# Graph layer with FFN: the first 17 tiles gathered before the table is complete, keys ordered by block, row and lane, and a rebuilt end

## What was changed

1. Keys hold, from the top, the block (6 bits), the table row (17 bits) and the lane in the block (7 bits); before, the target node (13 bits) stood above the row. The tiles of a block thus gather its rows in rising order.
2. The keys are turned before the last three blocks are projected; the first 17 tiles are gathered as soon as the table blocks that they can name are stored. The other gathers wait for all stores, as before. The last three blocks of the table are filled ahead of time by six copies of 1 MB.
3. The first forward pass sums 26 tiles before it works on the ranks and waits for the backward weights.
4. The forward sums are folded by 49 instructions with fixed addresses in place of 7 rounds of a loop.
5. The FFN layers of the last two blocks write banks of their own and stand behind and between other work; Newton steps of the layer norm of a late block take 2 instructions in place of 4.
6. Every second block of the output is stored by ScalarE's queue.

```diff
@@ keys (VectorE, once for each direction)
-    SENTINEL = TOP | (NB << 24) | PAD_ROW
+    SENTINEL = TOP | (NB << 24) | (PAD_ROW << LANE_OF_BLOCK)
-                link(v.tensor_scalar(work_i[0][0:EP, 0:EC], ends_i[d][0:EP, :], ROW_BITS, TOP,
+                if d == 0:
+                    link(v.tensor_scalar(typ_i[0:EP, :], typ_i[0:EP, :], LANE_OF_BLOCK, None, ALU.logical_shift_left))
+                key_d = skeys_i[0:EP, d, 0:EC]
+                link(v.tensor_scalar(work_i[0][0:EP, 0:EC], ends_i[d][0:EP, :], ROW_BITS, 63 << 24,
+                                     ALU.logical_shift_left, ALU.bitwise_and),
+                     v.tensor_scalar(work_i[1][0:EP, 0:EC], ends_i[1 - d][0:EP, :], 4 + LANE_OF_BLOCK, TOP,
                                      ALU.logical_shift_left, ALU.bitwise_or),
-                     v.tensor_scalar(work_i[1][0:EP, 0:EC], ends_i[1 - d][0:EP, :], 4, None, ALU.logical_shift_left))
+                     v.tensor_scalar(key_d, ends_i[d][0:EP, :], P - 1, None, ALU.bitwise_and))
...
@@ stores (SyncE)
+            def fill(n):
+                at = (NB - 3) * 2 * PIECE + n * PIECE
+                sp.dma_start(table_f[at:at + PIECE, :], table_f[n * PIECE:(n + 1) * PIECE, :]).then_inc(S["filled"], 16)
+            for n in range(6):
+                store_block(table_f, 3 + n, 3 + n, load=lambda a: fill(n) if a == 1 else None)
...
@@ gathers (GpSimd)
+            pool.wait_ge(S["first_rows"], 1)
+            pool.sem_inc(S["gather_go"], 1)
+            needed = pool.value_load(blk_i[0:1, 0, HALF + 1:HALF + 2], min_val=16, max_val=16 * NB)
+            for a in range(2):
+                pool.wait_ge(stored[a], needed)
+            gather(table_f, 0, False, halves=(0,))
             for a in range(2):
                 pool.wait_ge(stored[a], NB * 16)
-            with pool.Fori(0, PASSES - 1) as i:
+            gather(table_f, 0, False, halves=(1,))
+            with pool.Fori(1, PASSES - 1) as i:
@@ VectorE, before the first pass
-            for n in range(2 * ROW_EARLY):
+            for n in range(2 * EARLY_FIRST):
                 row_half(n, skeys[:, 1, :])
...
-            for half in range(2):
-                stage_half(0, half, 5 * half)
-
-            dve.wait_ge(S["turned"], NB + 1)
+            stage_half(0, 0, 0)
...
+            dve.sem_inc(S["first_rows"], 1)
+            stage_half(0, 1, 5)
+            for n in range(2 * EARLY_FIRST, 2 * ROW_EARLY):
+                row_half(n, skeys[:, 1, :])
+
+            dve.wait_ge(S["turned"], HELD_AT + LANE // D + 1)
@@ the fold (VectorE)
-            with dve.Fori(0, NB // CHUNK) as c:
-                fold_sums(c)
-                end_steps()
-                v.tensor_copy(padn[:, 3:4], iota_f[:, 0:1]).then_inc(S["folded"], 1)
-
+            for b in range(NB):
+                v.scalar_tensor_tensor(out=h[:, b, :], in0=acc[:, b, 0:D], scalar=inv[:, b:b + 1], in1=h[:, b, :],
+                                       op0=ALU.mult, op1=ALU.add).then_inc(S["folded"], 1)
@@ TensorE
             for q in range(4):
                 turn_keys(0, skeys[:, 0, :], q, bank[q])
-            project(NB - 1, (NB - 1) % 2)
+            for n in range(NB - 3, NB):
+                project(n, n % 2)
...
-            with pe.Fori(0, SORTED // 2) as j:
+            forward_pass(0, NB % 2, True, 1, ahead=FIRST_SUMS, after=send_ranks)
+            forward_pass(1, (1 + NB) % 2, True)
+            with pe.Fori(1, SORTED // 2) as j:
...
+            for m in range(HC):
+                hidden(NB - 2, m)
+            pe.wait_ge(S["added"], 2 * PASSES * TILES + 4)
+            for m in range(HC):
+                second(NB - 2, m)
             turn_late(NB - 1)
             router(NB - 1)
-            for m in range(HC):
-                hidden(NB - 1, m)
-            count_round(0)
+            for n in range(2):
+                count_round(n)
+                for m in range(HC // 2):
+                    hidden(NB - 1, HC // 2 * n + m)
+            count_round(2)
             for m in range(HC):
                 second(NB - 1, m)
-            for n in range(1, 9):
+            for n in range(3, 9):
                 count_round(n)
@@ output (ScalarE; SyncE keeps the even blocks)
+            with act.Fori(0, (NB - 1) // 2) as i:
+                act.wait_ge(S["fin_ready"], 2 * i + 3)
+                act.dma_start(out[bass.ds(i * 2 * P + P, P), :], h[:, bass.ds(2 * i + 1, 1), :].rearrange("p a d -> p (a d)")).then_inc(out_done[1], 16)
```

More of the change, by code:

```diff
@@ L20 @@
 ROW_BITS = 17
+LANE_OF_BLOCK = 7
 LANE_BITS = 11
@@ L62, in gnn_ffn_kernel @@
     ROW_EARLY = 20
+    EARLY_FIRST = 15
     ROW_PASSES = 10
@@ L322, in _ @@
             store_block(table_f, 2, 2, load_small)
-            with sp.Fori(3, NB) as i:
+            PIECE = R * P // 2
+            def fill(n):
[3 more added lines that the diff above has]
+                store_block(table_f, 3 + n, 3 + n, load=lambda a: fill(n) if a == 1 else None)
+            with sp.Fori(9, NB - 3) as i:
+                store_block(table_f, i, i)
+            sp.wait_ge(S["filled"], 6 * 16)
+            with sp.Fori(NB - 3, NB) as i:
                 store_block(table_f, i, i)
@@ L351, in _ @@
             with sp.Fori(0, (NB - 1) // 2) as i:
-                for a in range(2):
-                    sp.wait_ge(S["fin_ready"], 2 * i + a + 2)
-                    sp.dma_start(out[bass.ds(i * 2 * P + a * P, P), :], h[:, bass.ds(2 * i + a, 1), :].rearrange("p a d -> p (a d)")).then_inc(out_done[a], 16)
+                sp.wait_ge(S["fin_ready"], 2 * i + 2)
+                sp.dma_start(out[bass.ds(i * 2 * P, P), :], h[:, bass.ds(2 * i, 1), :].rearrange("p a d -> p (a d)")).then_inc(out_done[0], 16)
             sp.wait_ge(S["fin_ready"], NB + 1)
@@ L379, in _, with gather @@
             g.memset(grow[:, :, D:D + 1], 1.0).then_inc(S["pool_const"], 1)
-            def gather(table, i, backward, first=False, tiles=TILES):
-                for half in range(2):
+            def gather(table, i, backward, first=False, tiles=TILES, halves=(0, 1)):
+                for half in halves:
                     for t in range(min(HALF, tiles - half * HALF)):
@@ L454, in one_hots, with project_out @@
                 a_.activation(both, both, ACT.Relu, scale=-1.0, bias=1.0).then_inc(S["onehots_ready"], 1)
-            def project_out(n, following, odd, i=None, slot=None):
+            def project_out(n, following, odd, i=None, slot=None, between=None):
                 if following is not None:
@@ L468, in project_out @@
                     a_.activation(stage[:, half, at:at + 512], pj[k % 2][:, :], ACT.Copy).then_inc(S["proj_out"], 1)
+                    if between is not None:
+                        between(k)
                     if i is not None and k == 4 and following is not None:
@@ L489, in _, with first_one_hots @@
             act.wait_ge(S["stats_ready"], 3)
-            project_pairs(AHEAD - 2, NB - 1, 0)
+            project_pairs(AHEAD - 2, NB - 3, 0)
+            project_out(NB - 3, NB - 2, 0)
+            def first_one_hots(k):
+                if k == 0:
+                    act.wait_ge(S["half_ready"], 1)
+                for n in range(3 * k, min(3 * k + 3, HALF)):
+                    a_.activation(onehot[:, 0, n, :], iota_f[:, :], ACT.Abs, bias=loc_f[:, 0, n:n + 1]).then_inc(S["hot_parts"], 1)
+                if k == 6:
+                    act.wait_ge(S["hot_parts"], HALF)
+                    both = onehot[:, 0, :, :].rearrange("p s n -> p (s n)")
+                    a_.activation(both, both, ACT.Relu, scale=-1.0, bias=1.0).then_inc(S["onehots_ready"], 1)
+            project_out(NB - 2, NB - 1, 1, between=first_one_hots)
             project_out(NB - 1, 0, (NB - 1) % 2)
-            for half in range(2):
-                one_hots(0, half)
+            one_hots(0, 1)
             project_pairs(0, RING, NB)
@@ L889, in stage_half @@
                 v.tensor_tensor(loc_f[:, half, 0:HALF], pad_f[:, half, 0:HALF], loc_i[:, half, 0:HALF], ALU.subtract).then_inc(S["half_ready"], 1)
-            for half in range(2):
-                stage_half(0, half, 5 * half)
-            dve.wait_ge(S["turned"], NB + 1)
+            stage_half(0, 0, 0)
+            link(v.tensor_scalar(blk_i[0:1, 0, HALF:HALF + 1], keys[0:1, HALF:HALF + 1], 11 + LANE_OF_BLOCK, (64 << 6) - 1,
+                                 ALU.logical_shift_right, ALU.bitwise_and))
+            link(v.tensor_scalar(blk_i[0:1, 0, HALF:HALF + 1], blk_i[0:1, 0, HALF:HALF + 1], float(NB - 1), 1.0, ALU.min, ALU.add))
+            link(v.tensor_scalar(blk_i[0:1, 0, HALF + 1:HALF + 2], blk_i[0:1, 0, HALF:HALF + 1], 16.0, None, ALU.mult))
+            dve.sem_inc(S["first_rows"], 1)
[3 more added lines that the diff above has]
+            dve.wait_ge(S["turned"], HELD_AT + LANE // D + 1)
             bufs, pieces = [held[:, 1, :], held[:, 2, :]], 4
@@ L952, in prepare_ranks, with rank_blocks @@
                 dve.sem_inc(S["rank_ready"], 1)
+            def rank_blocks():
```

(50 more changed lines are left out.)

62 lines of the change are left out of this document (35 added, 27 removed).

## What the kernel has to compute

```python
def typed_pass(feat, W, bias, src_idx, dst_idx, etypes, norm_per_edge, n):
    proj = einsum('ni,rio->rno', feat, W)              # 16 tables of n x 256
    m = (proj[etypes, src_idx] + bias) * norm_per_edge[:, None]
    return segment_sum(m, dst_idx, num_segments=n)

def gnn(feat, ...):                                    # feat = layernorm(x)
    fwd = typed_pass(feat, Wf, forward_bias, src, dst, etypes, inv_degree(dst)[dst], n)
    bwd = typed_pass(feat, Wb, backward_bias, dst, src, etypes, inv_degree(src)[src], n)
    s = feat @ loop_weight
    return s + s + self_bias + fwd + bwd

def ffn(z, ...):                                       # z = layernorm(x), hidden size 1024
    weights = z @ wr + br
    sel_idx = top_k(weights, n // 2)[1][:n // 2 - 1]   # chosen rows
    y = gelu(z[sel_idx] @ w1 + b1) @ w2 + b2
    return zeros_like(z).at[sel_idx].set(y * weights[sel_idx]) + z

x = x + gnn(layernorm(x)); x = x + ffn(layernorm(x))
```

## Where the time went without the edit

| | before |
|---|---|
| time, median of 3 runs | 5056.6 us (5054.5 to 5058.2) |
| the profiled execution: its own time / its span | 5059.7 us / 5058.0 us |
| busy: TensorE, VectorE, ScalarE, GpSimd | 82%, 61%, 44%, 63% |
| mean granted TensorE clock | 0.88 |
| sort of the first direction complete | 643 us |
| first gather issued | 732.4 us |
| forward sums folded | 2877 to 2902 us |
| last tile summed | 4963 us |
| last loop, VectorE | 5014 to 5034 us |

### Profiler output for the unedited kernel

One profiled execution on the slowest core, in us unless ns is written; L12 is line 12 of the kernel. 1 busy time (PEld: TensorE's weight loads), 2 busy tenths in 40 slices (PEclk: granted clock), 3 DMA queues, 4 the chain that ended last, 5 costly groups with the idle time before them and its releaser, 6 DMA issues.

```text
span 5058.0 us, 74006 instructions
## 1 busy us (share of the span) xinstructions
PE 4172.0 (82%) x13090; PEld 2328.8 (46%) x13090; DVE 3087.9 (61%) x8565; ACT 2249.5 (44%) x5149; POOL 3187.1 (63%) x3338
## 2 busy tenths in 40 slices
PE   8999988777777877878887688888888888888883
PEld 4444435444444444444444355555555555555552
DVE  7999967665666666777543455555545455554555
ACT  3444444444444444435444444444444444444440
POOL 0000017777777777777777777777777777777771
PEclk9999999999999999999999787777777777777775
DMA  6333344444444454445554633333333333333333
GB/s 202 152 152 151 149 169 152 152 152 154 152 145 153 158 158 157 150 157 159 170 166 152 150 99 104 105 105 105 105 105 105 105 105 105 105 105 105 105 104 70
DMA packets 222251, 676.74 MB, mean 134 GB/s; under 512 B 59461, under 2 KB 90243, under 8 KB 197050
## 3 DMA queue, kind: packets, MB, share of 16 engines
q0 software_dynamic: 159264, 435.11, 30.9%
q1 hardware_dynamic: 62874, 240.59, 12.2%
HBM read 460.93 MB, written 214.54 MB: 134 GB/s over the span
## 4 chain that ended last, share of the span: by engine, by line
PE 39%; DMA 23%; POOL 17%; issue 10%; DVE 7%; DVEq 2%; POOLq 1%; ACT 1%; SPq 0%; ACTq 0%
PE bank L1282 17%; PE bank L1341 16%; POOL g_mem L397 14%; DMA g_mem<-table_f,rows_i 13%; DMA stage<-table_b,rows_i 4%; DMA g_mem<-table_b,rows_i 4%; DVE acc_mem L921 3%; POOL stage L397 3%; PE bank L1415 2%; PE bank L1408 2%; DMA w_mem<-table_b,rows_i 1%; DVE h_mem L725 1%; DVEq L911 1%; ACT oh_mem L451 0%; DVEq L921 0%
## 5 line engine op out<-in xcount | busy, mean ns | idle before, releaser
L921 DVE TENSOR_TENSOR acc_mem<-bank,acc_mem 128x257 f32 x3318 | 1410.8, 425 | 1764.5 <-PE bank L1341 1266.3
L1341 PE MATMUL bank<-g_mem,oh_mem 128*128 128x257 f32 x4984 | 1879.1, 486 | 610.0 <-DMA g_mem<-table_f,rows_i 309.1
L397 POOL DMA_INDIRECT g_mem<-table_f,rows_i x1659 | 1610.4, 971 | 1146.4 <-issue 891.1
L1341 PEld LDWEIGHTS bank<-g_mem,oh_mem 128*128 128x128 f32 x4984 | 956.1, 224 | 1635.1 <-DVE acc_mem L921 766.0
L1282 PE MATMUL bank<-w_mem,xts 128*128 128x512 f32 x3136 | 1450.1, 602 | 8.6 <-ACT stage L468 8.1
L451 ACT ACTIVATE oh_mem<-iota_f,loc_f 128x128 f32<-128x128 f32 x3332 | 993.2, 388 | 592.0 <-DVE loc_f L889 592.0
L468 ACT ACTIVATE stage<-bank 128x512 f32<-128x512 f32 x784 | 461.6, 594 | 1290.3 <-PE bank L1282 1277.8
L397 POOL DMA_INDIRECT g_mem<-table_b,rows_i x833 | 790.8, 949 | 261.5 <-issue 181.9
L1282 PEld LDWEIGHTS bank<-w_mem,xts 128*128 128x128 f32 x3136 | 597.0, 194 | 576.1 <-issue 543.6
L397 POOL DMA_INDIRECT stage<-table_b,rows_i x730 | 692.6, 949 | 222.4 <-issue 153.5
L1341 PE MATMUL bank<-stage,oh_mem 128*128 128x257 f32 x1460 | 467.9, 419 | 95.5 <-DMA stage<-table_b,rows_i 50.0
(11 more groups left out here) (231 smaller groups left out, 1891.3 us busy)
## 6 DMA issues: line engine op xcount, KB each, us to landing
table_f<-stage SPq DMA_DIRECT2D x98, 1024.0 KB, 3.9
table_b<-stage SPq DMA_DIRECT2D x98, 1024.0 KB, 4.4
g_mem<-table_f,rows_i POOLq DMA_INDIRECT x1659, 2.8
g_mem<-table_b,rows_i POOLq DMA_INDIRECT x833, 2.7
stage<-table_b,rows_i POOLq DMA_INDIRECT x730, 2.8
out<-h_mem SPq DMA_DIRECT2D x48, 128.0 KB, 1.7
w_mem<-in_wf SPq DMA_DIRECT2D x4, 1024.0 KB, 9.8
w_mem<-in_wb SPq DMA_DIRECT2D x2, 2048.0 KB, 13.7
```

The lines of the kernel that those rows point to most:

```text
L397: g.indirect_dma_start(rows[:, s, 0:D], None, table, bass.IndirectOffsetOnAxis(rows_i[:, half, t:t + 1], 0)).then_inc(done, 16)
L921: v.tensor_tensor(to, ring[t % 4][:, 0:D + 1], to, ALU.add).then_inc(S["added"], count)
L1341: te.matmul(ring[t % 4][:, 0:D + 1], onehot[:, half, s, :], rows[:, at, :], start=True, stop=True).then_inc(S["mm_done"], count)
```

## A guess before measuring

The prediction took GpSimd's indirect gathers, about 1.25 us a tile, to pace the kernel. Front 21, fold 4, layers 5 and stores 18, less 2 for copies and keys, made 46 us: 5011 us, range 4995 to 5028 us.

## On the chip

The edit hardly moved the run time (-0.41%).

| | before | changed |
|---|---|---|
| time, median of 6 runs each | 5056.5 us (5054.5 to 5058.2) | 5037.2 us (5035.2 to 5039.7) |
| ratio, with its 95% interval | | 0.9959 (0.9949 to 0.9968) |
| the profiled execution: its own time / its span | 5059.7 / 5058.0 us | 5037.5 / 5035.4 us |
| first gather issued | 732.4 us | 697.3 us |
| forward sums folded | 2877.2 to 2902.0 us | 2867.2 to 2886.7 us |

The change is faster by 19.3 us, and the forecast was 46 us. The page of the changed kernel shows little of that: busy times, the chain and the groups are close to those of before.

What follows compares the result with a forecast made beforehand.

Steps and rivals of the forecast that it cites:

- the allowance for the longer keys: Under the projection before the first gathers: the copies and the longer keys were allowed a cost of 2 us.
- The forecast had 18 us here: Output stores at the end: two queues should nearly keep up with VectorE, gaining 18 us.
- 17 x 1.25 = 21 us: Front: 17 tiles gathered before the last table store, tile 17 at about the same time as before; 21 us gained.
- The sums of 26 tiles no longer wait for the backward weights, so slots come free in time: First forward pass: sums ahead of the backward weights free slots for gathers in time; no separate size given.
- They should go at their busy time ... 4 us gained: Fold between directions: 49 operations with fixed addresses at 0.41 us each, 20 us instead of 24.8 us; 4 us gained.
- About 5 us gained of the 10 us of two layers that stood ahead of the counting rounds: Behind the last tile: layers of 6.2 and 3.6 us move between the counting rounds; about 5 us gained.
- A shift of this chain should reach the end: GpSimd's gathers through the passes: other work fits beneath them almost wholly, so an earlier start should reach the end.
- The way to a slower kernel: All 3222 gathers: close addresses might cost 0.03 us each, 97 us, giving 5108 us; slower had chance 0.05.
- the 13 gathers in 20 us: Padding tiles reading one row: taken as 1.54 us a gather at DMA share 0.99, support for the slower case.

## Afterwards

### Why the prediction was wrong

The forecast was 5011 us, 46 us less than before; measured were 5037.2 us, 19.3 us less, outside the range of 4995 to 5028 us. The direction was right. Two of its steps failed. The slots for gathered rows did not come free in time in the first pass, which cost 10.7 us of the start that had been won. And the fold in one run, which was to gain 4 us, held a gather of GpSimd for 16.3 us and lost 4.8 us. A third, the allowance for the longer keys, was 2 us too small. With the first pass rearranged, a product of the histogram moved out of the keys' way and the fold broken into groups of seven, the kernel took 5013.2 us, where on the same chip the kernel before took 5056.1 us and the changed kernel 5037.4 us. That is 24.2 us less than the changed kernel, where 27 us were missing. These are medians; the profiled executions of the two differ by 14.6 us, as the one with the three edits was the slowest of its five.

Below, the lead is how much earlier the changed kernel starts the same gather than the kernel before; gathers are numbered from 0.

**The gain is mostly the end.** 17.0 of the 22.6 us between the two spans lie behind the start of the last loop: 49 stores issued by one queue took 38.8 us, by two queues 21.7 us. No run took the second queue away alone. The forecast had 18 us here.

**"17 x 1.25 = 21 us" at the front, less 2 us.** The step was that 17 tiles are gathered before the table is complete and the 18th at the same time as before. The 17 early gathers were made, from 697.3 to 719.8 us. But gather 17 went at 736.4 us instead of 732.4 us, a cost of 4 us, twice the 2 us allowed. The 2 us were allowed for copies and keys under the projection; the 4 us came from the keys: three more passes of VectorE over 1650 elements make its next step begin at 120.6 us instead of 116.9 us, and a small product of the edge histogram, which TensorE computes between the projections, waits 2.4 us for it. TensorE then takes 3.3 us, at a granted clock of 0.50, for four matmuls that take 1.9 us at the full clock, and the last store of the table landed at 735.6 us instead of 731.1 us. With that product placed two banks later the wait was gone and gather 17 went at 731.5 us, although the six copies of 1 MB that fill the end of the table were still made.

**"The sums of 26 tiles no longer wait for the backward weights, so slots come free in time".** This step failed, and it is the largest miss. The lead fell from 18.4 us at gather 34 to 7.7 us at gather 51. The forecast took the backward weights as the only thing that held TensorE before, and did not count what stands between the 26 sums and the projection: the sums go at VectorE's pace, 0.97 us each (731.3 to 756.6 us), since its sort steps lie between its adds, then 7.3 us for the ranks. So the projection of the first pass began at 763.9 us instead of 753.8 us, although the weights were there 8 us earlier (issued at 736.3 us, landed 19.2 us later). Behind each bank only one tile was left to sum, so a slot came free every 2.15 us where GpSimd issues a gather every 1.25 us. The next pass began at 788.7 us, as before (788.8 us). With 18 tiles summed ahead and two behind each bank the projection began at 753.9 us, the next pass at 779.1 us, and the lead at gather 51 was 17.1 us.

**"They should go at their busy time ... 4 us gained" at the fold.** The fold took 19.5 us instead of 24.8 us, as forecast, and the lead fell by 4.8 us across it: GpSimd was held in one gather for 16.3 us until 0.8 us behind the fold's end. VectorE's own row was right; what its gaps gave to the engine beside it was not asked. With a wait after every seventh operation and nothing else changed, no gather lasted over 1.3 us, and the lead rose by 5.0 us. Between lost and gained lie some 10 us. As a loop again the fold took 24.2 us and the lead kept its place. In four traces with the unbroken run the lead fell by 3.1 to 4.8 us.

The Trainium skill, "SBUF — State Buffer", section "Who interferes with whom", states that VectorE and GpSimd share a pair of SBUF ports, and that a VectorE instruction with two SBUF inputs contends with a GpSimd instruction that reads SBUF; the section "SBUF: two separate sides" says that one of them then waits until the other's instruction is over. Each fold operation has two inputs from SBUF and each gather reads its row numbers there, so the page fits the held gather in kind. The first of these sections also reports a two-input VectorE operation that did not stall a DMA issued from GpSimd; here the gather was held. The trace differs in length too: a fold operation lasts 0.48 us, the gather was held across some 40 of them, and where the run was broken after seven no gather lasted over 1.3 us. The measurement decides; that the port is the means is argued, not shown.

**About 5 us gained of the 10 us of two layers that stood ahead of the counting rounds.** Measured were 3.2 us between the last gather (a lead of 2.4 us) and the last loop (5.6 us), and only 1.2 us of them lie behind the last sum. That sum was added at 4966.0 us before, not at 4963 us as the table ahead of the change says, and at 4961.6 us in the changed kernel; the 2.0 us ahead of it belong in part to half a second layer (1.7 us) that no longer stands between the last sums. Behind it the two layers of the second-last block now hold TensorE to 4970.2 us, and a half hidden layer of 3.6 us and a second layer of 3.55 us still stand ahead of a round in the chain.

**"A shift of this chain should reach the end".** In this trace it nearly did: from gather 51 the lead moved by 1 us over 1600 gathers of the forward passes, and in the backward passes it fell by 1.4 us. It does not hold in every trace. The same kernel lost 2.5 us in the forward passes when it ran again, and the two kernels with the histogram's product placed later lost 6.5 and 7.5 us there and 4.5 and 3.7 us in the backward passes, mostly since their median gather took 949 ns in place of 946 ns. Why stays open.

**The way to a slower kernel, a tile's rows close together in the table.** It did not happen: 1630 gathers in 2100 us of forward passes against 1637, at the same DMA share. Its price also rested on a misread row: the 13 gathers in 20 us, read as 1.54 us each, were issued 1.25 us apart, and then GpSimd had nothing to gather for 8.5 us. What the padding tiles do cost is DMA time, a share of 0.99 for the bytes that take 0.50 elsewhere, and the last forward gather of the kernel before landed 18.3 us after its issue.

### What to carry to other kernels

An early start is worth what is left of it after the first buffers are full: follow the lead of the same instruction through both traces, and look in the first round for work that was put between the freeing of slots, here a rank step and a single sum behind each projection. Where an engine's work is packed without gaps, look at what the engine beside it issues in that time; a wait after every seventh operation cost 0.7 us of VectorE's time here (20.2 in place of 19.5 us) and gave back 10. And when one product waits a little longer, the clock that TensorE loses counts as well as the wait.

### What the runs showed of the hardware

An indirect gather of GpSimd that starts inside an unbroken run of VectorE operations with two SBUF inputs can be held until the run ends. It was seen in all four traces with the fold of 49 operations in one run: the gather lasted 16.32, 13.95, 14.74 and 13.95 us and ended 0.8 us behind the run each time, though it began 4.0 to 6.4 us into it; the gathers before it in the run took 0.95 to 1.3 us. In the traces of the fold in groups of seven (2.8 us) or as a loop, none lasted over 1.3 us. Why the first few gathers of a run pass and a later one does not stays open.

Gathers whose 128 rows lie in rising order in a narrow part of the table are as cheap as rows from all over it (a DMA share of 0.49 against 0.50 at 155 GB/s), while padding tiles that name one row 128 times take a share of 0.99 at 149 to 155 GB/s, beside a store, and of 0.93 at 77 GB/s without one, where ordinary gathers take 0.36 at 105 GB/s.

After a wait of 2.4 us between products TensorE's granted clock was at the lower level: 0.50 from 121 to 124 us, and 0.91 in the stretch from 120 to 140 us, where it was 1.00 with the wait removed.
